# A moving average with states on partitions, split into 256-token spans between the attention blocks, and a softmax in halves, in explicit step orders

### What is the reference?

```python
def attn(x, delta, alpha, beta, gamma, omega):       # x: 16 x 512 x 128, 16 states
    p, a = sigmoid(delta), sigmoid(alpha)
    q = 1.0 - p * a
    kernel = p * beta * exp(arange(512) * log(q))    # channel, state, tap
    k = einsum('dnl,dn->dl', kernel, gamma * sqrt(1 / 16))
    return causal_convolution(x, k) + x * omega

def layer(x, ...):                                   # twice
    q, k, v = split(shift_token(x) @ wqkv)           # 8 heads of 64
    q, k = rotary_xpos(l2norm(q) * qs, l2norm(k) * ks)
    x = x + local_attention(q, k, v) @ wo            # windows of 64, own and last
    h = layernorm(shift_token(x)) * lg + lb
    a, g = split(h @ w1 + b1)                        # 341 and 341
    return x + (a * gelu(g)) @ w2 + b2

x = x + attn(layernorm(x), ...)
x = x + layer(layer(layernorm(x)))
```

### What does the change do?

The states of 8 channels lie on 128 partitions, in 16 groups; the waves grow to 128 taps instead of 512, and 16 matmuls with a sparse factor sum the states and give four stretches of 128 taps. The convolution goes by pairs of blocks (256 tokens of one sequence), each with its own forward and backward product; the second pair of a sequence adds a carry. Queries and keys are projected, rotated, scaled and transposed as steps of their own, keys often first; scores, exponentials, transposes and values are split into even and odd heads. The query is now scaled by its norm on GpSimd, and the exponential takes only the maximum as bias. The output bias b2 becomes a row of w2. Staging buffers no longer share space with working tiles. Each engine has one explicit list of steps instead of lags.

```diff
-SP_ORDER = [("shift_in", 0), ("store", 8), ("mlp_in", 5), ("shift_v", 2)]
-PE_ORDER = [("values", 4), ("mlp_up", 6), ("score", 2), ("transpose_out", 4), ("transpose_in", 0), ("conv_back", 1),
...
+PE_ORDER = """
+warmup0 warmup1 warmup2 warmup3 fwda0 taps0 warmup4 tspec0 tspec1 warmup5 backa0 fwdb0 warmup6 tbias0 tin0 warmup7
+qproj0 tin1 kproj0 warmup8 fwda1 kproj1 backb0 qproj1 warmup9 warmup10 tk0 vproj0 tq0 warmup11 score0 fwdb1 backa1
+tpo0 tpe0 vproj1 tin2 tk1 tq1 tin3 valo0 vale0 score1 kproj2 qproj2 tout0 backb1 tpo1 tpe1 valo1 vale1 tin4 vproj2
...
+tpe14 tk15 tq15 tpo14 score15 valo14 vale14 tpo15 tout14 mt6 tpe15 valo15 vale15 wout14 tout15 wout15 upa6 upb6 upc6
+down6 mt7 upa7 upb7 upc7 down7
...
+POOL_ORDER = """
+init0 power1 power2 power3 power4 power5 power6 yrs0 power7 ynorm0 power8 tables0 wqkvlo0 wqkvlo1 yrs1 ynorm1 wqkvlo2
+pads0 zrs0 znorm0 wqkvlo3 carried0 yrs2 ynorm2 caddb0 addq0 wqkvlo4 rnorm0 addk0 sck0 scq0 wqkvlo5 yrs3 zrs1 ynorm3
...
+            def taps(s):
+                t_low_free()
+                pe.wait_ge(grown, DOUBLINGS + 1)
...
+                for g in range(GROUPS):
+                    nc.tensor.matmul(p_t[:, g * TAPS * CHANNELS:(g + 1) * TAPS * CHANNELS], waves[:, g, :],
+                                     spread[:, g, :, :].rearrange("p a c -> p (a c)"), start=(g == 0), stop=True, skip_group_check=True)
...
+            def forward(i):
+
+                need(pe, ln_done[0], CB * (i + 1))
...
+                for f in range(FTILES):
+                    for a in range(2):
+                        last = nc.tensor.matmul(p_v[:, f * P:(f + 1) * P], wave[:, a, f, :], y[:, CB * i + a],
+                                                start=(a == 0), stop=(a == 1))
...
+            def backward(c):
+
+                small_free()
...
+                for a in range(2):
+                    for f in range(FTILES):
+                        last = nc.tensor.matmul(p_mlp[:, a * P:(a + 1) * P], back[:, f, a * P:(a + 1) * P],
+                                                image[:, c, f * P:(f + 1) * P], start=(f == 0), stop=(f == FTILES - 1))
...
+                for v in range(2):
+                    for a in range(2):
+                        rows = slice(a * WINDOW, (a + 1) * WINDOW)
+                        kind = 1 if b == 0 and v == 0 else 0
+                        nc.tensor.matmul(p_s[v * WINDOW:(v + 1) * WINDOW, a * 512:(a + 1) * 512], eye[rows, :],
+                                         band[rows, kind, :].unsqueeze(1).broadcast_to([WINDOW, PAIRS, P]),
+                                         start=True, stop=False, skip_group_check=True)
+                need(pe, qt_copied, m + 1)
+                need(pe, kt_copied, m + 1)
...
+            def tpe(m):
+                need(pe, even_exp, m + 1)
+                t_low_free()
+                for j in range(PAIRS):
+                    last = nc.tensor.transpose(p_t[:, j * P:(j + 1) * P], pS[:, m % 2, j, :], ident[:, :])
+                last.then_inc(even_mm, 1)
...
+            def exponent(m, a):
+                for j in range(a * PAIRS, (a + 1) * PAIRS):
+                    last = nc.scalar.activation(pS[:, m % 2, j, :], p_s[:, j * P:(j + 1) * P], ACT.Exp, bias=nmax[:, m % 2, j:j + 1])
+                return last
...
+            def grow(j):
+
+                size = 1 << j
+                need(dve, power_done, j + 1)
+                need(dve, grown, j + 1)
+                nc.vector.tensor_tensor(waves[:, :, size:2 * size], waves[:, :, 0:size],
+                                        powers[:, j, :].unsqueeze(2).broadcast_to([P, GROUPS, size]), ALU.mult).then_inc(grown, 1)
...
+            def scq(m):
+                need(pool, q_added, m + 1)
+                need(pool, qt_mm, m - 1)
+                scale(m, 0).then_inc(q_scaled, 1)
```

### What did one profiled run look like?

The page is one execution under the profiler, slowest core; times in us unless marked ns, Lnnn a source line. Parts: engine busy times, 40 slices in busy tenths (PEclk is TensorE's granted clock), DMA queues, the critical chain, the costliest instruction groups (busy, mean ns, idle before and its releaser), DMA issues. The chain is left out here.

```text
span 278.6 us, 5930 instructions; the slowest of 8 cores (275.1 to 278.6 us)
## 1 busy us (share of the span) xinstructions
PE 215.0 (77%) x2058; PEld 173.4 (62%) x2058; DVE 192.5 (69%) x408; ACT 157.9 (57%) x339; POOL 156.4 (56%) x157
## 2 busy tenths in 40 slices
PE   8618658278477889889889997987989897887544
PEld 2506448156355667677777776876877686677533
DVE  4695994798655777787688687768777677445322
ACT  2068000602384695596696958759687685874211
POOL 3225904558977666775679379568646946203030
PEclk9775896569867999999999999999999999999959
DMA  5987000000121200200030011012002003000000
GB/s 103 287 220 222 0 0 11 1 0 0 28 48 43 45 1 2 64 10 2 15 83 4 5 36 38 2 36 63 2 7 58 18 9 98 2 11 21 10 19 19
DMA packets 13572, 11.46 MB, mean 41 GB/s; under 512 B 6718, under 2 KB 10728, under 8 KB 13544
## 3 DMA queue, kind: packets, MB, share of 16 engines
q1 hardware_dynamic: 13544, 11.09, 16.1%
HBM read 5.78 MB, written 0.52 MB: 23 GB/s over the span
## 5 line engine op out<-in xcount | busy, mean ns | idle before, releaser
L1105 POOL TENSOR_TENSOR rn<-ss,minus_half 128x16 f32<-128x16 f32 x16 | 46.6, 2910 | 16.2 <-DVE ss L923 15.5
L697 ACT ACTIVATE pS<-p_s,nbias,rn 128x128 f32<-128x128 f32 x128 | 46.4, 473 | 0.1
L334 PE MATMUL p_qk<-wqkv,hT 128*128 128x512 f32 x96 | 29.1, 442 | 11.5 <-DVE hT L891 11.5
L1086 POOL TENSOR_TENSOR qk<-t 128x512 f32<-128x512 f32 x16 | 20.4, 1276 | 24.5 <-DVE t L902 24.5
L334 PEld LDWEIGHTS p_qk<-wqkv,hT 128*128 128x128 f32 x96 | 18.3, 205 | 18.9 <-DVE hT L891 15.6
L927 DVE TENSOR_REDUCE nmax<-p_s 128x8 f32<-128x1024 f32 x16 | 19.6, 1224 | 13.0 <-PE p_s L488 13.0
L508 PE MATMUL p_qk<-Vs,pT 128*64 128x65 f32 x256 | 18.0, 223 | 10.7 <-ACT sq L663 10.7
L921 DVE TENSOR_REDUCE ss<-sq 128x16 f32<-128x1024 f32 x16 | 19.5, 1217 | 9.5 <-ACT sq L663 9.5
L898 DVE TENSOR_TENSOR t<-p_qk,tab 128x512 f32<-128x512 f32 x32 | 21.9, 684 | 5.6 <-PE p_qk L334 5.4
L508 PEld LDWEIGHTS p_qk<-Vs,pT 128*64 128x64 f32 x256 | 16.1, 137 | 13.9 <-issue 13.8
L655 ACT ACTIVATE hT<-p_small 128x128 fp32r<-128x128 f32 x16 | 4.4, 276 | 33.9 <-PE p_small L436 33.9
(11 more groups left out here) (116 smaller groups left out, 542.9 us busy)
## 6 DMA issues: line engine op xcount, KB each, us to landing
Vs<-V SPq DMA_DIRECT2D x28, 130.0 KB, 2.4
t<-in_wqkv_dram SPq DMA_DIRECT2D x1, 768.0 KB, 11.0
hidden<-in_wqkv_dram SPq DMA_DIRECT2D x1, 768.0 KB, 5.6
outs<-in_w_dram SPq DMA_DIRECT2D x2, 341.0 KB, 9.2
x<-in_x_dram SPq DMA_DIRECT2D x4, 128.0 KB, 5.3
wave<-in_wave_dram SPq DMA_DIRECT2D x1, 512.0 KB, 6.3
back<-in_back_dram SPq DMA_DIRECT2D x1, 512.0 KB, 6.4
tab<-in_rope_dram SPq DMA_DIRECT2D x1, 512.0 KB, 12.0
```

The source lines that it names most:

```text
L334: last = nc.tensor.matmul(out, weights(a), moving(b), start=(k == 0), stop=(k == 2))
L697: last = nc.scalar.activation(pS[:, m % 2, j, :], p_s[:, j * P:(j + 1) * P], ACT.Exp, bias=nbias[:, m % 2, j:j + 1], scale=rn[:, m % 2, h: ...
L1086: nc.gpsimd.tensor_tensor(qk[:, m % 2, 0:INNER], t1[:, m % 2, 0:INNER], t2[:, m % 2, 0:INNER], ALU.add).then_inc(q_added, 1)
L1105: nc.gpsimd.tensor_tensor(rn[:, m % 2, :], ss[:, m % 2, :], minus_half[:, :], ALU.pow).then_inc(rn_done, 1)
```

### How long did it take before?

| what | before |
|---|---|
| measured time, median of 3 | 280.37 us (278.36 to 281.99) |
| profiled execution, span of the slowest core | 278.6 us (cores 275.1 to 278.6) |
| TensorE matmuls busy (PE) | 215.0 us (77%) |
| VectorE busy (DVE) | 192.5 us (69%) |
| ScalarE busy (ACT) | 157.9 us (57%) |
| GpSimd busy (POOL) | 156.4 us (56%) |

### What happened to the run time?

The edit saved 8.7% of the run time.

The changed kernel takes 255.71 us (median of 5 runs, 255.34 to 263.02), the kernel before 281.99 us (median of 5); the ratio is 0.9132 (95% interval 0.9049 to 0.9215). The lines here are from core 3, at 0.980, with a span of 251.6 us against 278.6 before.

The account below looks back on a forecast made before the run. The prediction split the time into head, steady part and drain, with TensorE busiest (89%) in the steady part. Its terms gave 280 - 19 + 5 - 8 - 9 = 249 us; it predicted 248 us, range 236 to 262.

Parts of the forecast that it names:

- 19 us off the head: Ahead of the first projection: no sums over states, only pair 0's convolution needed first; 57 us falls to near 38.
- Some 5 us given back by the rest of the convolution: In the early blocks: the remaining convolution moves in there and adds some 5 us.
- 8 us from halves and finer order: In the steady part: softmax in halves and finer step order save 0.5 us a block, 8 us in all.
- 9 from the drain: After the last projection: halves, separate transposes and one engine hop less in the MLP's norm save 9 us.
- The way to end slower: Steady blocks: norms ahead of both scalings on GpSimd raise the period to 13 us, about 293 us total; slower had 0.04.

### Why was the prediction right, and where a term missed?

The forecast was 248 us, from 236 to 262, and faster at 0.91; 255.7 us were measured, 0.9132 of the time before. The direction and the range hold, the middle lay 7.7 us low. That the range holds is in part luck: a saving that the forecast did not see, the shorter exponentials, stood in for gains from halves and orders that came short, and without that saving the kernel took 265.05 us, above 262.

**Main cause.** The attention blocks start earlier: the first projection comes at 37.3 instead of 57.0 us on the two cores shown, and at 36.9 instead of 54.5 in the medians over cores, 17.6 us earlier. They wait for one pair of blocks of the moving average instead of the first 256 positions of both sequences, for taps that are built without sums over states, and for less work queued ahead of the first block. With the whole moving average put back ahead of the blocks, by the lists alone, the kernel took 278.8 us, 0.9959 of the time before: the gain was all but gone. In that run 27.1 us of later start came out as 23.2 us of later end. At this rate, 0.86, the 17.6 us are worth some 15 us, which is an estimate. The rest is the exponentials: with a scale operand given back to them alone, the kernel took 265.05 us, 9.4 us more. Both together are some 24.5, near the 24.3 us that the ratio makes of 279.8, the median of the kernel before beside these runs; the two were not undone together.

**19 us off the head.** The size came out: 19.7 us on the two cores shown, 17.6 in the medians. The reasons came out in part. The forecast gave the sums over states and the spreading of the convolution as its two reasons. The taps alone, put into the kernel before, moved the start by only 6.8 us (5.1 in the medians) and the time by 1 or 2. For the spreading, the forecast took it that all 512 positions stood ahead of the first block; in the kernel before, the second half's backward product started at 62.1 us, behind the first projection. And it left out the steps between the first block's transpose and its projection. Before, the transpose started 7.0 us ahead of the projection, as its copies stood behind weight preparation on ScalarE and the second half's products on VectorE; after, it started 2.1 us ahead. So some 5 of the 19.7 us come from there, and the remainder beyond the taps from spreading and the new order of the head. How these divide was not run.

**Some 5 us given back by the rest of the convolution.** Right: without it between the blocks, the way from the first to the last projection was 171.3 us instead of 175.2, 3.9 us less.

**8 us from halves and finer order, 9 from the drain.** This is the term that missed. Net of the 5 us given back it made -12 us behind the first projection; -7.3 were measured (221.6 to 214.3 us, and -7.4 in the medians). In the medians the drain behind the last exponential fell by 4.7 us (28.4 to 23.7) and not by 9; the way from the first to the last exponential grew by 1.2 (171.8 to 173.0), with the rest of the convolution now in it. The reason missed as well. The forecast saw the query's scaling on GpSimd only as a cost. What it left out is that the scale leaves the exponential, which falls from 472 to 381 ns, 8 x 91 ns = 0.7 us a block. With the operand put back, the stretch behind the first projection is 222.9 us long, no shorter than before the change. So in these lists and without the shorter exponentials the halves and orders, net of the second scaling, do not quite pay for the convolution that the blocks now carry, where the forecast had them earn 12 us more than that. The shorter drain does not come from the operand: with it put back, the drain is 24.5 us in the median. The Trainium skill, page "ScalarE: Activation LUTs", section "What ACT_TABLE_LOAD costs", says that each per-partition pointer operand of an ACTIVATE adds about 93 ns; the traces agree, with 91 ns between 472 and 381.

**The way to end slower.** The rival was that norms ahead of both scalings on GpSimd raise the period to 13 us a block. It did not happen: from the first to the last exponential 173.0 us passed, 11.5 for each of 15 steps, and in the two steady stretches shown for the changed kernel (120 to 150 and 180 to 210 us) GpSimd was busy for 22.3 to 22.5 us of 30, and TensorE for 28.2 to 29.0.

**Rivals.** The clock of the head is no source: without the warm-up matmuls between the steps the granted clock was 0.76 and 0.90 in 20 to 60 us instead of 0.99 and 1.00, and the ratio to before was 0.9143 instead of 0.9132. Keys and odd heads first is a small one: with queries and even heads first throughout, the cores at a clock of 0.949 and more span 253.6 us in the median, against 251.5. What halves are worth by themselves stays open. Joining them by waits in the same lists made spans of 278.9 to 283.3 us on the cores with the higher clock, but those lists were made for halves. The output bias as a row of w2 and the separate staging buffers were not run alone.

### What carries over to other kernels?

Start the steady work as soon as its first tile's inputs exist, and weave the rest of the preparation into it. What a microsecond of start is worth at the end has to be measured: here a start 27.1 us later came out as 23.2 us (0.86 for each), and a start that the taps alone made 5.1 us earlier in the kernel before came out as 3.3. Look too at what stands in the queues between the first block's first step and its second: before the change that was 5 us more than after it. When a factor moves from one engine to another, price both ends: the engine that loses an operand may gain more than the other pays. An explicit list is fitted to its waits: letting either half of the softmax wait for the other, in unchanged lists, cost 30 us, more than the whole change brought.

### What did the runs show of the hardware that was not expected?

An exponential of 128 x 128 takes 381 ns with a bias alone from memory and 472 ns with a scale of ones beside it; 91 ns in each of 128 make 11.6 us of ScalarE. They cost 9.4 us of the kernel's time in one run, and 8.7 us in the medians of single cores over five. Dropping the warm-up matmuls lowered the granted clock from 0.99 to 0.76 in 20 to 40 us, and the first projection still started 2.4 us earlier, 1.5 in the medians.
